# A fused Mamba block and ternary FFN in 32 half steps a chunk: row factors made one body sooner, a copy moved to VectorE, and rounding casts moved between half steps

**Profile.** The page is one execution under the profiler, slowest core; times in us unless marked ns, Lnnn a source line. Parts: engine busy times, 40 slices in busy tenths (PEclk is TensorE's granted clock), DMA queues, the critical chain, the costliest instruction groups (busy, mean ns, idle before and its releaser), DMA issues.

```text
span 1579.7 us, 27006 instructions
## 1 busy us (share of the span) xinstructions
PE 1347.9 (85%) x9264; PEld 1216.6 (77%) x9264; DVE 1292.9 (82%) x1963; ACT 1217.7 (77%) x2635; POOL 1135.2 (72%) x1351
## 2 busy tenths in 40 slices
PE   6665898898979889898988989898898979888897
PEld 4344788887868878787888878788887868877797
DVE  6999897878879787887978788797878879787852
ACT  6564778888787888878788887878888787887663
POOL 4656587787868778686877868687786868777621
PEclk8575899999999999999999999999999999998999
DMA  7401010101010010111101010100101111010100
GB/s 263 138 28 34 29 29 22 42 29 43 29 42 29 22 42 29 42 29 40 30 23 42 29 43 29 41 30 22 42 29 43 29 42 29 22 36 29 29 3 16
DMA packets 39165, 63.17 MB, mean 40 GB/s; under 512 B 5248, under 2 KB 19456, under 8 KB 38928
## 3 DMA queue, kind: packets, MB, share of 16 engines
q10 hardware_dynamic: 18944, 33.83, 6.9%
q1 hardware_dynamic: 19984, 26.02, 5.0%
HBM read 55.38 MB, written 4.46 MB: 38 GB/s over the span
## 4 chain that ended last, share of the span: by engine, by line
ACT 27%; DVE 27%; POOL 19%; PE 14%; issue 11%; SPq 0%; DMA 0%; POOLq 0%; DVEq 0%; ACTq 0%
DVE S L1681 10%; POOL S L582 8%; DVE acc L1695 7%; PE hP L764 5%; POOL Glo L655 5%; ACT dA L1256 4%; DVE hP L1710 4%; ACT Rw L1456 3%; ACT L1456 2%; ACT Rw L1391 2%; ACT hP L1343 2%; ACT o L1288 2%; ACT Rw L1450 2%; DVE stats L1666 1%; PE sT L800 1%
## 5 line engine op out<-in xcount | busy, mean ns | idle before, releaser
L1681 DVE TENSOR_TENSOR_SCAN S<-dA,S 128x512 f32<-128x512 f32 x512 | 620.4, 1212 | 148.0 <-ACT dA L1256 73.6
L582 POOL TENSOR_TENSOR S<-X,Bs 128x1024 f32<-128x1024 f32 x255 | 609.6, 2391 | 172.3 <-PE sT L800 141.7
L1256 ACT ACTIVATE dA<-delta,A 128x255 f32<-128x255 f32 x1024 | 445.6, 469 | 228.9 <-DVE S L1681 227.5
L776 PE MATMUL fP<-Ghi,w_h 128*128 128x256 f32 x1736 | 439.0, 292 | 0.7 <-DVE o L1754 0.6
L777 PE MATMUL fP<-Glo,w_h 128*128 128x256 f32 x1736 | 418.5, 280 | 0.0
L800 PE MATMUL sT<-ident,S 128*128 128x128 f32 x2048 | 333.2, 290 | 92.4 <-DVE acc L1695 89.8
L1695 DVE SCALAR_TENSOR_TENSOR acc<-sT,CT,acc 128x512 f32<-128x512 f32 x480 | 348.0, 728 | 38.6 <-PE sT L800 38.0
L800 PEld LDWEIGHTS sT<-ident,S 128*128 128x128 f32 x2048 | 252.6, 149 | 137.2 <-DVE S L1681 74.1
L776 PEld LDWEIGHTS fP<-Ghi,w_h 128*128 128x128 f32 x1736 | 327.2, 188 | 4.0 <-ACT Rw L1450 1.2
L777 PEld LDWEIGHTS fP<-Glo,w_h 128*128 128x128 f32 x1736 | 327.3, 189 | 0.4
L655 POOL TENSOR_TENSOR Glo<-Rw,Ghi 128x1024 fp32r<-128x1024 f32 x86 | 202.6, 2356 | 60.3 <-ACT Ghi L1462 46.8
(11 more groups left out here) (271 smaller groups left out, 2267.4 us busy)
## 6 DMA issues: line engine op xcount, KB each, us to landing
Bs<-b_rows ACTq DMA_DIRECT2D x128, 256.0 KB, 3.2
xh<-in_x SPq DMA_DIRECT2D x16, 256.0 KB, 3.9
xt<-in_x SPq DMA_DIRECT2D x16, 256.0 KB, 4.1
out<-x SPq DMA_DIRECT2D x15, 256.0 KB, 3.1
Rw<-in_w SPq DMA_DIRECT2D x4, 512.0 KB, 4.2
Rw<-in_h SPq DMA_DIRECT2D x4, 512.0 KB, 5.4
delta<-in_h SPq DMA_DIRECT2D x3, 512.0 KB, 4.4
X<-in_h SPq DMA_DIRECT2D x3, 512.0 KB, 7.2
```

What stands on the lines that cost most here:

```text
L582: pool.tensor_tensor(s[:, :, :], X[par][:, :, :], row[:, None, :].broadcast_to([P, DT, T]), ALU.mult).then_inc(scan_pool.sem, 1)
L776: pe.matmul(dst, w[:, i, cols_], hi[:, i, :], start=(j == 0), stop=False)
L1256: a = act.activation(dA[half][:, i, 1:], delta[par][:, d, 1:], ACT.Exp, scale=A[:, d * N + n:d * N + n + 1])
L1681: a = dve.tensor_tensor_scan(pair, dA[half][:, :, :].rearrange("p d t -> p (d t)"), pair, 0.0, ALU.mult, ALU.add)
```

**Old kernel.**

| what | value |
|---|---|
| time, median of 3 runs | 1581.29 us (1579.59 to 1582.81) |
| the profiled execution, its own time | 1581.47 us |
| its span in the profile | 1579.7 us |
| busy over the span | PE 85%, VectorE (DVE) 82%, ScalarE (ACT) 77%, GpSimd (POOL) 72% |
| chain that ended last | ACT 27%, DVE 27%, POOL 19%, PE 14%, issue 11% |
| one body, 692.9 to 784.7 us: busy | PE 81.77, DVE 76.84, ACT 74.89, POOL 71.34 of 91.80 us |
| granted clock in that body | 0.93 |

**Task.**

```python
x = x + layernorm(mamba(layernorm(x)))
x = x + layernorm(ffn(layernorm(x)))

def mamba(x):                       # d_model 256, d_inner 512, d_state 16, conv 4
    h = rmsnorm(x) * norm_w
    u, z = split(h @ in_proj.T)
    uc = silu(causal_conv4(u) + conv_b)
    dt, B, C = split(uc @ x_proj.T)
    dt = softplus(dt @ dt_proj.T + dt_proj_b)
    h_t = exp(dt * A) * h_(t-1) + dt * B * uc      # a scan over time for each of 16 states
    y = sum_n C_n * h_n + uc * D
    return (y * silu(z)) @ out_proj.T + x

def ffn(x):                         # 256 -> 1024 -> 1024 -> 1024 -> 256, ternary weights
    h = silu(x @ w1.T * s1) * (x @ w2.T * s2)
    h = gelu(h @ h1.T * s_h1)
    h = gelu(h @ h2.T * s_h2)
    return h @ w3.T * s3
```

**Change tried.** It moves work between half steps and engines; what is computed stays the same.

- The statistics of the head's input (`bn_stats`, `bn_aggr` of `xh`, VectorE) and the row factors made of them (`head_factors`, GpSimd) were made in half step 3 of the body before the chunk's scan. Now they are made one body sooner, the statistics in half step 13 and the factors in half step 20 (chunk 1 in half step 3, as before). The load of `xh` is issued sooner in SyncE's list.
- The two copies of `z` out of PSUM go from ScalarE (half steps 11 and 12) to VectorE (both in half step 12).
- The roundings of the second GELU's halves go from half steps 11 and 12 to 12 and 13, behind the decays of those half steps.
- The rounding of the first half of SiLU's product goes from half step 20 to 19, in front of the end's normalisation.
- On VectorE the statistics of `o` go from half step 5 to 4, and the four steps that multiply SiLU's tiles from 2+2 (half steps 19, 21) to 2+1+1 (19, 20, 21). GpSimd's last addition `x1 + o` goes from half step 20 to 21.

```diff
+        ahead_vec = Steps(sem("ahead_vec"), ["x_stats", "x_aggr"])
+        def rows_ahead(c, hs, late):
+            return ([c + 1] if c < 2 and hs == 3 else []) + ([c + 2] if 1 <= c < CHUNKS - 2 and hs == late else [])
 # SyncE: ahead of the tail's pieces, no longer behind the store of x_out
+                if head and c + 2 < CHUNKS:
+                    sp.wait_ge(head_act.sem, head_act.at(c + 1, "hn"))
+                    sp.dma_start(xh[:, :, :], x_in[c + 2]).then_inc(xh_in.sem, 16)
...
 # GpSimd
-                if hs == 3:
-                    pool.wait_ge(head_vec.sem, head_vec.at(h, "x_aggr"))
-                    head_factors(h)
-                if hs == 20:
+                if hs == 21:
                     pool.wait_ge(end_act.sem, end_act.at(g, "norm"))
                     pool.tensor_tensor(x1[gp][:, :, :], x1[gp][:, :, :], o[:, :, :], ALU.add).then_inc(end_pool.sem, 1)
+                    for h in rows_ahead(c, hs, 20):
+                        pool.wait_ge(ahead_vec.sem, ahead_vec.at(h, "x_aggr"))
+                        head_factors(h)
...
 # TensorE
-                        pe.wait_ge(head_act.sem, head_act.at(h, ("z0", "z1")[q - 2]))
+                        pe.wait_ge(head_vec.sem, head_vec.at(h, ("z0", "z1")[q - 2]))
 # ScalarE
-                if hs in (11, 12):
-                    q = hs - 11
-                    ...
-                    act.wait_ge(head_pe.sem, head_pe.at(h, f"z{q}"))
-                    act.copy(z[hp][:, 2 * q:2 * q + 2, :], hP[(q + 1) % 2][:, :, :]).then_inc(head_act.sem, 1)
-                if hs in (20, 22):
-                    half = 1 if hs == 20 else 0
+                if hs in (19, 22):
+                    half = 1 if hs == 19 else 0
...
-                if hs == 12:
-                    round_half(g, end_act, "gelu2_1", 1)
+                if hs in (12, 13):
+                    round_half(g, end_act, f"gelu2_{hs - 12}", hs - 12)
...
                 if hs == 11:
-                    round_half(g, end_act, "gelu2_0", 0)
                     gelu(g, end_act, f"h2_{HM - 1}", 1)
                     act.preload_act_table_set(LN_EXP)
...
+                    if tail and hs == 19:
+                        tail_step(c - 1, 1 - par, hs)
                     if end:
                         end_step(c - 2, par, hs)
-                    if tail and hs != 22:
+                    if tail and hs not in (19, 22):
                         tail_step(c - 1, 1 - par, hs)
 # VectorE
-                if hs == 3:
-                    dve.wait_ge(xh_in.sem, xh_in.at(h, "landed"))
-                    stats(head_vec, h, ("x_stats", "x_aggr"), xh, hstat, hmv)
+                if hs == 12:
+                    ...
+                    for q in range(2):
+                        dve.wait_ge(head_pe.sem, head_pe.at(h, f"z{q}"))
+                        dve.tensor_scalar(z[hp][:, 2 * q:2 * q + 2, :], hP[(q + 1) % 2][:, :, :], 1.0, None,
+                                          ALU.mult).then_inc(head_vec.sem, 1)
-                if hs == 5:
                     dve.wait_ge(tail_vec.sem, tail_vec.at(f, "o_add"))
                     stats(tail_vec, f, ("o_stats", "o_aggr"), o, tstat, tmv)
-                if hs in (19, 21):
-                    for i in B_ORDER[hs - 19:hs - 17]:
+                if hs in (19, 20, 21):
+                    for i in {19: B_ORDER[:2], 20: B_ORDER[2:3], 21: B_ORDER[3:]}[hs]:
+                    for h in rows_ahead(c, hs, 13):
+                        dve.wait_ge(xh_in.sem, xh_in.at(h, "landed"))
+                        stats(ahead_vec, h, ("x_stats", "x_aggr"), xh, hstat, hmv)
```

More of the change, by code:

```diff
@@ L177, in build @@
         B_ORDER = [(i + HM // 4) % (HM // 2) for i in range(HM // 2)]
+        ahead_vec = Steps(sem("ahead_vec"), ["x_stats", "x_aggr"])
         head_vec = Steps(sem("head_vec"),
-                         ["x_stats", "x_aggr", "tap0", "tap1", "tap2",
+                         ["z0", "z1", "tap0", "tap1", "tap2",
                           "sum", "res", "delta"])
@@ L188, in build @@
         head_act = Steps(sem("head_act"),
-                         ["hn", "hT", "halo", "z0", "z1", "u0", "u1", "cbase", "silu0", "silu1",
+                         ["hn", "hT", "halo", "u0", "u1", "cbase", "silu0", "silu1",
                           "zs", "dtx", "ct", "v0", "v1", "e", "l", "first_decay"])
@@ L197, in build @@
         end_act = Steps(sem("end_act"), [f"h2_{m}" for m in range(HM - 1)]
-                        + ["gelu2_0", f"h2_{HM - 1}", "hi2_0", "gelu2_1", "hi2_1", "w3", "norm"])
+                        + ["gelu2_0", f"h2_{HM - 1}", "gelu2_1", "hi2_0", "hi2_1", "w3", "norm"])
         head_pe = Steps(sem("head_pe"), ["hT", "z0", "z1", "u0", "u1", "xp", "cT", "d0", "d1"])
@@ L482, in body @@
                     sp.dma_start(x_out[c - 2], x1[par][:, :, :]).then_inc(out_stored.sem, 16)
-                if head and not (isinstance(c, int) and c + 2 >= CHUNKS):
-                    sp.wait_ge(head_act.sem, head_act.at(c + 1, "hn"))
-                    sp.dma_start(xh[:, :, :], x_in[c + 2]).then_inc(xh_in.sem, 16)
                 if scan:
@@ L1326, in head_step @@
                     halo(h, first)
-                if hs in (11, 12):
-                    q = hs - 11
-                    if q == 0:
-                        staging_free(h, 6)
-                        act.wait_ge(tail_pe.sem, tail_pe.at(h - 2, "out"))
-                    act.wait_ge(head_pe.sem, head_pe.at(h, f"z{q}"))
-                    act.copy(z[hp][:, 2 * q:2 * q + 2, :], hP[(q + 1) % 2][:, :, :]).then_inc(head_act.sem, 1)
                 if hs in (13, 14):
@@ L1397, in silus @@
                                        ACT.Silu).then_inc(head_act.sem, 1)
-                    act.wait_ge(head_act.sem, head_act.at(h, "z1"))
+                    act.wait_ge(head_vec.sem, head_vec.at(h, "z1"))
                     act.activation(z[hp][:, :, :], z[hp][:, :, :], ACT.Silu).then_inc(head_act.sem, 1)
@@ L1425, in tail_step @@
                                            scale=c_("w1_s", m)).then_inc(tail_act.sem, 1)
-                if hs in (20, 22):
-                    half = 1 if hs == 20 else 0
+                if hs in (19, 22):
+                    half = 1 if hs == 19 else 0
                     rows = slice(half * HM // 2, (half + 1) * HM // 2)
-                    if hs == 20:
+                    if hs == 19:
                         act.wait_ge(end_pe.sem, end_pe.at(f - 1, "w3"))
@@ L1646, in _ @@
         def _(dve):
-            start(dve, first_vec, last_vec, head_vec, scan_vec, acc_vec, tail_vec, end_vec)
+            start(dve, ahead_vec, first_vec, last_vec, head_vec, scan_vec, acc_vec, tail_vec, end_vec)
             for half in range(2):
@@ L1698, in head_step @@
             def head_step(h, hp, hs):
-                if hs == 3:
-                    dve.wait_ge(xh_in.sem, xh_in.at(h, "landed"))
-                    stats(head_vec, h, ("x_stats", "x_aggr"), xh, hstat, hmv)
+                if hs == 12:
+                    if h == 1:
+                        dve.wait_ge(stage_marked, max(s for s in range(S_COUNT) if STAGE_BUF[s] == 6) + 1)
+                    dve.wait_ge(tail_pe.sem, tail_pe.at(h - 2, "out"))
+                    for q in range(2):
+                        dve.wait_ge(head_pe.sem, head_pe.at(h, f"z{q}"))
+                        dve.tensor_scalar(z[hp][:, 2 * q:2 * q + 2, :], hP[(q + 1) % 2][:, :, :], 1.0, None,
+                                          ALU.mult).then_inc(head_vec.sem, 1)
                 if hs in (15, 16, 17):
@@ L1851, in _ @@
             wait_first(first_vec, "X1")
+            dve.sem_inc(ahead_vec.sem, ahead_vec.per_chunk)
             dve.sem_inc(head_vec.sem, head_vec.per_chunk)
```

**After the run.** Change in run time: -2.9%.

The changed kernel takes 1536.0 us (1534.28 to 1537.79, four runs) beside 1582.05 us for the kernel before on the same chip. The ratio is 0.9712, with a 95% interval of 0.9695 to 0.9728: 46 us less. The prediction was 1538 us.

What follows compares the result with a forecast made beforehand. No engine fills the 91.8 us body; a chain from engine to engine sets it. Savings of 2.7, 1.0 and 0.5 us sum to 4.2, cut to 3.1 us, times fourteen: 43 us, or 1538 us, range 1511 to 1567 us.

Steps and rivals of the forecast that it cites:

- The row factors: Half steps 3 to 7: with GpSimd's factors and VectorE's statistics moved away, the scan's wait for S goes; 2.7 us a body saved.
- z and the roundings: Half steps 11 to 15: rounding and z copy leave ScalarE's chain, decays come 1.6 us sooner; 1.0 us a body saved.
- The third place: Half steps 19 to 22: rounding ahead of the norm lets GpSimd's Glo start sooner, partly paid by the factors; 0.5 us a body.
- The discount: About three quarters of the 4.2 us a body taken, 3.1 us, since a shortened chain meets waits on TensorE's matmuls of h2.
- the first term: Half steps 3 to 7: GpSimd's row factors leave the chain ahead of VectorE's scan; 2.7 us a body saved.
- The strongest way to slower: VectorE's z copies hold up scans and transposes, late roundings delay w3: 1.3 us a body lost, 1600 us; chance of slower 0.06.

**Why the time was right and two terms of its sum were not.**

The change made the kernel 46 us faster (1582.05 to 1536.0 us), where 43 us were forecast. The main cause is two blockages taken out of each middle body. First, VectorE in place of ScalarE copies z out of PSUM, which lets TensorE go on and ScalarE's list become shorter: alone this took the kernel to 1560.0 us, 21 us less. Second, GpSimd no longer makes the row factors where the scan waits for its S: putting them back into the changed kernel gave 1554.8 us, 19 us more. The two do not simply add up: the factors' move alone gave 19 to 41 us from run to run (median 1546.9 us), for it too lets TensorE keep its clock in some bodies. Measured between ScalarE's table loads, thirteen bodies gained 13.7 us up to the second GELU, 23.9 us from there to SiLU and 8.1 us behind it.

**The row factors: the cause was right, its size was not.** The prediction counted 2.7 us a body, the whole wait of the scan for GpSimd. The stretch up to the second GELU fell by 0.7 us in ten bodies (27.16 to 26.46 us) and by 2.2 us in three (to 24.93 us), 1.05 us in the mean. Behind GpSimd's chain stood TensorE's, from out_proj to the last h2 product, nearly as long. Even where TensorE keeps its full clock, no body of any kernel here gained more than 2.3 us in this stretch. After the change TensorE's chain is the bound, as one addition shows. Eight matmuls without use in TensorE's idle 2.07 us ahead of out_proj kept its clock at 2.4 GHz. out_proj then took 3.72 us in every body in place of 5.41 us in ten of thirteen, the stretch was 24.9 us in all of them, and the kernel took 1522.8 us. The same eight in the kernel before changed neither this stretch (27.16 to 27.20 us) nor the time (1581.6 us, ratio 0.9996), for there GpSimd set the stretch. The page "TensorE: Matmul & The Clock Gate" of the Trainium skill says under "What's actually happening" that this gate has two states, 1.2 and 2.4 GHz, that recent activity chooses between them, and that the monitor runs on its own time, so that the same kernel can meet it at different points. By that rule, the trace agrees: the same idle 2.07 us was followed by a granted clock of 0.50 in ten bodies and of 1.00 in the three others.

The prediction read this stretch from a body in which out_proj happened to run at the full clock. There TensorE had 0.65 us to spare in one slice of 2 us, the first row below. In a body with the halved clock (the other rows) it had nothing left in any slice from 594 us on. Both are of the kernel before (stretch: length, busy us of PE, PEld, DVE, ACT, POOL, granted clock, DMA share, GB/s).

```profile
691.63:693.63 2.00, 1.35 (x12) 1.11 (x11) 2.00 (x3) 1.25 (x3) 1.81 (x6) 1.00 0.00 0
```

```profile
594.34:596.34 2.00, 2.00 (x6) 1.64 (x5) 1.96 (x3) 2.00 (x7) 1.92 (x3) 0.50 0.05 14
596.34:598.34 2.00, 2.00 (x10) 1.65 (x10) 1.96 (x7) 0.81 (x4) 2.00 (x2) 0.75 0.00 0
598.34:600.34 2.00, 2.00 (x20) 2.00 (x19) 2.00 (x3) 1.14 (x3) 1.78 (x6) 1.00 0.01 4
```

**z and the roundings: undersized, and half of its reason was wrong.** The prediction counted 1.0 us a body, and put it down to decays that come 1.6 us sooner, 1.04 us of that by the rounding that leaves. Measured from the second GELU to SiLU it was 1.84 us. The decays did come sooner, by 1.28 us (6.50 us behind the table load before, 5.22 us after), but the gain does not hang on them. With the copies alone, and both roundings of the second GELU left in place, they came only 0.48 us sooner, and yet this stretch was 24.30 us; with the roundings moved as well it was 24.43 us. So the rounding gave nothing here. A rounding that goes from one place of ScalarE's list to another behind it still stands ahead of the convolution's base, which VectorE waits for, and the whole gain of this stretch lies ahead of that base (13.05 us from the table load to it before, 11.17 us after). What did count were two things of about the same size. One is what leaves the list, two copies at 0.49 us from start to start of the next. The other is the engine behind the copy. TensorE had stood idle for 2.5 to 3.0 us for it and made the first u product (u0) in 3.3 to 3.7 us, and ScalarE then waited 0.9 us for u0 and u1 (0.6 us in the body that the prediction read). With VectorE copying, TensorE is never idle there and makes u0 in 1.89 us. How much each is worth can be read from the kernel before with the eight extra matmuls. In three of its bodies u0 and u1 ran at the full clock with the copies still on ScalarE, and the stretch was 25.27 us in place of 26.31 us: the clock is 1.04 us, and the copies' leaving brings the other 0.97 us, down to 24.30 us. The prediction had seen TensorE's wait but gave it no term.

**The third place: right in size, its cause not taken apart.** 0.5 us a body was counted for GpSimd's earlier subtraction (Glo) behind SiLU. The stretch behind SiLU fell by 0.53 us in bodies of the usual form (38.61 to 38.08 us), and by as much with the row factors put back in their old place; the rest of the 8.1 us is the one body before that was 1.2 us longer there. So the factors, 3.4 us long, cost nothing in their new place, where 4.7 us had been idle. Whether the rounding or the shift of VectorE's products and GpSimd's last addition brings the 0.53 us was not tested.

**The discount.** The forecast's sum of 4.2 us was cut to 3.1 us a body for waits on TensorE in the h2 products. That is indeed where the first term went. The mean over thirteen bodies is 3.5 us: the first term lost 1.65 us, the second won 0.84 us, and the end was close because these errors have opposite signs, not because each was right. In that the close hit of 1538 us is luck.

**The strongest way to slower** was that VectorE would be held up by its copies of z. It waits 0.4 us for TensorE's second product there, in a place where it had waited 3.5 us for the decays, so it did not come about. The other half of it, later roundings that delay the FFN's last product (w3), is there: ScalarE waits 1.1 us for it in place of 0.8 us, and not at all with the copies alone. In the profiled execution of the changed kernel this costs nothing that can be seen. But with the eight extra matmuls, and with the row factors put back, five of thirteen bodies had w3 at the halved clock, ScalarE waited 2.6 to 2.7 us for it, and each of these bodies took 1.1 to 1.2 us more. So the late roundings bring nothing and may cost something; the changed kernel with the roundings left in place was not run.

**What stays open.** The row factors' move alone took from 1540 to 1562 us, a far wider spread than any other kernel here. Its profiled execution, the slowest, has bodies of 88.8 us where both out_proj and u ran at 2.4 GHz, and of 91.4 to 91.6 us where neither did (two of each kind 1.4 us longer, behind SiLU). What decides for one or the other in a given body was not found.

**What to carry to other kernels.**

When a wait is taken away, the gain is the distance to the next chain, not the length of the wait; measure that distance in several bodies, and in those where TensorE's clock was halved, since its chain is longest there. A copy or another small step on which TensorE waits can cost more than its own length, because the matmuls behind the idle time can run at the halved clock: two copies of 0.49 us cost 1.97 us here. Moving work along the list of one engine gains nothing as long as the step that the others wait for comes after both places; giving it to an engine that is idle there does.

**What the runs showed of the hardware.**

- An idle stretch of 2.07 us ahead of the same sixteen matmuls was followed by 5.41 us of them in some bodies and 3.72 us in others, in one execution. Matmuls without use in the gap (1.95 us of them) made it 3.72 us in all thirteen bodies and were worth 13 us of 1536.
- Such filling matmuls have to be counted in time, not in number. Sixteen 128x128 float32 matmuls came out as 32 records and 3.74 us and delayed the work behind them by 1.3 us, which took back what the clock gave.
- In the execution with the eight extra matmuls, the matmuls of w3 ran at a granted clock of 1.00 in eight bodies and of 0.50 to 0.58 (slices of 2 us) in five. ScalarE, which reads their result, waited 1.04 to 1.06 us in the eight and 2.64 to 2.69 us in the five.
- One kernel here, the one with the row factors' move alone, spreads by 22 us (1540.08 to 1562.40 us) from run to run, where the others spread by 3 to 6 us. Its mean granted clock goes from 0.908 in the slowest run to 0.934 in the fastest. Whether the clock causes the whole of the spread is not shown, as only the slowest run has a profile.
